# Expert weights by tanh on ScalarE, written into the rows to send

**Profiler page.** The page is one execution under the profiler, slowest core; times in us unless marked ns, Lnnn a source line. Parts: engine busy times, 40 slices in busy tenths (PEclk is TensorE's granted clock), DMA queues, the critical chain, the costliest instruction groups (busy, mean ns, idle before and its releaser), DMA issues.

```text
span 195.2 us, 3843 instructions
## 1 busy us (share of the span) xinstructions
PE 163.8 (84%) x1102; PEld 144.0 (74%) x1103; DVE 101.1 (52%) x305; ACT 106.7 (55%) x295; POOL 86.6 (44%) x91
## 2 busy tenths in 40 slices
PE   5689998999999996977935699999999999999200
PEld 5678886999988896766925569887898788898200
DVE  1777456599487999998654013323233133233013
ACT  0567939843577787693360036665656556655200
POOL 4323987672324446847887002432323324234402
PEclk9999999999999999999995769999999999999955
DMA  4899999999930000000111120111112111110054
GB/s 91 272 331 387 347 234 196 201 204 140 284 113 0 0 0 17 31 14 2 58 41 55 41 55 17 42 39 51 37 41 58 31 36 41 37 35 4 0 173 150
DMA packets 23830, 19.04 MB, mean 98 GB/s; under 512 B 3157, under 2 KB 19954, under 8 KB 23813
## 3 DMA queue, kind: packets, MB, share of 16 engines
q1 hardware_dynamic: 21536, 16.62, 35.6%
q0 software_dynamic: 1248, 2.12, 3.4%
q10 hardware_dynamic: 1029, 0.08, 0.4%
HBM read 11.45 MB, written 7.82 MB: 99 GB/s over the span
## 4 chain that ended last, share of the span: by engine, by line
PE 60%; DVE 17%; DMA 8%; issue 4%; POOL 4%; ACT 3%; DVEq 1%; SPq 1%; ACTq 0%; POOLq 0%
PE bank L1302 11%; PE bank L1016 9%; PE bank L1019 9%; PE bank L1017 8%; PE bank L1290 6%; PE bank L1239 4%; PE bank L1090 4%; PE bank L1165 3%; POOL dispatched L469 3%; DVE nM L806 3%; DMA CTX<-in_ctx_dram 3%; DMA PR<-returned 2%; DVE PR L816 2%; DVE RS L822 2%; PE bank L1081 2%
## 5 line engine op out<-in xcount | busy, mean ns | idle before, releaser
L505 POOL DMA_INDIRECT returned<-WS x23 | 22.6, 980 | 54.8 <-ACT WS L695 54.8
L994 DVE TENSOR_TENSOR HC<-SG,bank 128x256 f32<-128x256 f32 x46 | 17.3, 418 | 46.7 <-ACT SG L679 41.9
L450 POOL TENSOR_TENSOR PR<-PR,RI 128x1232 f32<-128x1232 f32 (+1 forms) x8 | 17.5, 2188 | 17.7 <-DVE RI L824 17.7
L1302 PE MATMUL bank<-W,HC 128*128 x184 | 24.6, 276 | 0.8 <-ACT HC L685 0.8
L1302 PEld LDWEIGHTS bank<-W,HC 128*128 128x128 f32 x184 | 22.4, 191 | 3.4 <-issue 1.6
L1016 PE MATMUL bank<-W_hi,XT_hi 128*128 x46 | 20.7, 449 | 0.8 <-DVE XT_lo L983 0.8
L1165 PE MATMUL bank<-VO,early 128*128 128x128 f32 (+1 forms) x160 | 20.2, 276 | 0.0
L1165 PEld LDWEIGHTS bank<-VO,early 128*128 128x128 f32 (+1 forms) x160 | 18.9, 192 | 0.0
L610 ACT ACTIVATE early<-bank 128x384 f32<-128x384 f32 (+2 forms) x24 | 11.4, 491 | 13.5 <-PE bank L1151 12.9
L1025 PE MATMUL bank<-identf 128*128 128x128 f32 x74 | 14.0, 370 | 5.6 <-DVE row_of L977 3.6
L1017 PE MATMUL bank<-W_hi,XT_lo 128*128 x46 | 18.5, 401 | 0.0
(11 more groups left out here) (161 smaller groups left out, 353.9 us busy)
## 6 DMA issues: line engine op xcount, KB each, us to landing
dispatched<-padrow SPq DMA_DIRECT2D x1, 2340.0 KB, 29.3
dispatched<-padrow SPq DMA_DIRECT2D x1, 2275.0 KB, 17.7
W<-in_L_ffn_w_dram SPq DMA_DIRECT2D x2, 1024.0 KB, 13.2
WS<-dispatched SPq DMA_DIRECT2D x23, 65.0 KB, 1.8
WS<-in_L_ffn_w_dram SPq DMA_DIRECT2D x2, 512.0 KB, 9.1
VO<-in_L_ffn_w_dram SPq DMA_DIRECT2D x2, 512.0 KB, 11.3
PR<-returned SPq DMA_DIRECT2D x4, 256.0 KB, 3.5
X<-in_x_dram SPq DMA_DIRECT2D x2, 256.0 KB, 4.7
```

The source lines that it names most:

```text
L450: nc.gpsimd.tensor_tensor(v, v, RI[:, u, h0:H].unsqueeze(2).to_broadcast([P, H - h0, J]), ALU.mult).then_inc(probs_ready, 1)
L505: gp.indirect_dma_start(returned[:, :], bass.IndirectOffsetOnAxis(RT[:, k, D:D + 1].bitcast(U32), 0), YO[:, k, :], None, bounds_check=RETU ...
L994: nc.vector.tensor_tensor(HH[:, u, cs], SG[:, u, cs], UP[u][:, cs], ALU.mult).then_inc(he_ready, 1)
L1302: last = nc.tensor.matmul(DP[:, 0:D], HT[:, u, c, :], W2[:, bass.ds(e, 1), c * P:(c + 1) * P].rearrange("p a f -> p (a f)"), start=c == 0, ...
```

**Old kernel.**

| what | value |
|---|---|
| time, median of 3 runs | 196.98 us (196.4 to 199.18) |
| time of the profiled execution | 196.97 us |
| its span, first to last instruction | 195.2 us |
| TensorE matmul busy | 163.8 us (84%) |
| VectorE busy | 101.1 us (52%) |
| ScalarE busy | 106.7 us (55%) |
| GpSimd busy | 86.6 us (44%) |
| mean granted clock of TensorE | 0.947 |

**Computes.**

```python
logits = x @ gate_w + gate_b
probs = jax.nn.softmax(logits.astype(jnp.float32), axis=-1)
top_w, top_idx = jax.lax.top_k(probs, TOP_K)            # TOP_K = 2 of 8 experts
top_w = top_w / jnp.sum(top_w, axis=-1, keepdims=True)
...
h = jax.nn.silu(jnp.einsum('td,edf->tef', x, w1)) * jnp.einsum('td,edf->tef', x, w3)
out_e = jnp.einsum('tef,efd->ted', h, w2)
out = jnp.einsum('ted,te->td', out_e, combine)
...
x = x + jnp.tanh(g_ffn[0]) * ffn(layernorm(x))
```

**Patch.** The numerators by exp with their sum, the negated maximum, the reciprocal and the write of the weights on VectorE go. ScalarE halves the second logit with a negative sign, takes tanh of half the difference, and writes both weights into the rows with `Identity`, whose scale and bias are plus or minus half of tanh(g_ffn). The writing waits, for pair 1, for the dispatches of pair 0. GpSimd's dispatch waits for the weights with a semaphore of its own. `Steps.link(x)` lets an engine count x and wait for it; `did` counts alone, `wait` waits for all that were counted.

```diff
@@ -460,6 +460,7 @@
                 if n == 0:
                     gp.wait_ge(slots_ready, i + 1)
                     gp.wait_ge(row_copied, i + 1)
+                    gp.wait_ge(weights_ready, i + 1)
                     if reuses_rows(i):
                         gp.wait_ge(rows_out, i * 64)
                         steps.did(nc.gpsimd.tensor_tensor(row_dest, row_dest, pair_step[:, :, :], ALU.add))
@@ -512,6 +513,8 @@
 
         @block.scalar
         def _(act):
+            steps = Steps(act, act_steps)
+
             for n, v in enumerate((ln_g, ln_b)):
                 act.dma_start(lng[:, n:n + 1], v.rearrange("(p a) -> p a", a=1)).then_inc(ld_vec, 16)
             act.dma_start(CTX[:, :, :], ctx_in.rearrange("b j d -> j b d")).then_inc(ld_ctx, 16)
@@ -558,6 +561,9 @@
                 if j == 0:
                     act.wait_ge(ld_gate, 32)
                     nc.scalar.activation(tg[:, :], gates[:, :], ACT.Tanh).then_inc(tg_ready, 1)
+                    act.wait_ge(tg_ready, 1)
+                    nc.scalar.activation(tg_half[:, 0:1], tg[:, 1:2], ACT.Copy, scale=0.5)
+                    steps.did(nc.scalar.activation(tg_half[:, 1:2], tg[:, 1:2], ACT.Copy, scale=-0.5))
                     act.wait_ge(ld_cvec, 32)
                     act.wait_ge(cT_ready, 1)
                     nc.scalar.activation(CN[:, :], CP[:, 0:B * J], ACT.Identity, bias=lng[:, 3:4],
@@ -629,13 +635,18 @@
 
             def weigh_choices(i):
 
-                act.wait_ge(ntop_ready, i + 1)
-                if from_(i, 1):
-                    act.wait_ge(slots_ready, i)
+                act.wait_ge(top_ready, i + 1)
+                steps.link(nc.scalar.activation(half_second[:, :], MX[:, :, 1], ACT.Copy, scale=-0.5))
                 for n in range(2):
-                    last = nc.scalar.activation(e2[:, n, :], MX[:, n, 0:2], ACT.Exp, bias=ntop[:, n:n + 1],
-                                                accum_out=esum[:, n:n + 1])
-                last.then_inc(e2_ready, 1)
+                    steps.did(nc.scalar.activation(t2[:, n:n + 1], MX[:, n, 0:1], ACT.Tanh,
+                                                   bias=half_second[:, n:n + 1], scale=0.5))
+                steps.wait()
+                if reuses_rows(i):
+                    act.wait_ge(rows_out, i * 64)
+                for k in range(2):
+                    last = nc.scalar.activation(rows_of(i)[:, :, k, D + 1:D + 2].rearrange("p t a -> p (t a)"), t2[:, :],
+                                                ACT.Identity, bias=tg_half[:, 0:1], scale=tg_half[:, k:k + 1])
+                last.then_inc(weights_ready, 1)
 
             def pair_turn(i):
                 copy_probs(2 * i - 2)
@@ -855,10 +866,12 @@
                 dve.wait_ge(logits_ready, i + 1)
                 nc.vector.tensor_tensor(LG[:, :, :], lg_ps[is_last(i)], GB[:, :].unsqueeze(1).to_broadcast([P, 2, E]), ALU.add)
                 dve.drain()
+                if from_(i, 1):
+                    dve.wait_ge(weights_ready, i)
                 for n in range(2):
                     last = nc.vector.max(MX[:, n, :], LG[:, n, :])
-                steps.link(last)
-                nc.vector.tensor_scalar(ntop[:, :], MX[:, :, 0], -1.0, None, ALU.mult).then_inc(ntop_ready, 1)
+                last.then_inc(top_ready, 1)
+                dve.wait_ge(top_ready, i + 1)
                 for n in range(2):
                     last = nc.vector.max_index(IX[:, n, :], MX[:, n, :], LG[:, n, :])
                 steps.link(last)
@@ -868,15 +881,9 @@
 
             def place(i):
 
-                dve.wait_ge(e2_ready, i + 1)
-                steps.link(nc.vector.reciprocal(esinv[:, :], esum[:, :]))
+                dve.wait_ge(rank_ready, i + 1)
                 if reuses_rows(i):
                     dve.wait_ge(rows_out, i * 64)
-
-                nc.vector.scalar_tensor_tensor(rows_of(i)[:, :, :, D + 1:D + 2].rearrange("p t k a -> p t (k a)"), e2[:, :, :],
-                                               tg[:, 1:2], esinv[:, :].unsqueeze(2).to_broadcast([P, 2, 2]), ALU.mult,
-                                               ALU.mult)
-                dve.wait_ge(rank_ready, i + 1)
                 steps.link(nc.vector.tensor_tensor(prod[:, :, :, :], pick[:, :, :, :],
                                                    rk_ps[is_last(i)].unsqueeze(2).to_broadcast([P, 2, 2, E]), ALU.mult))
                 with nc.allow_low_precision("slot numbers are whole numbers below 2^24"):
```

More of the change, by code:

```diff
@@ L169, in gated_block_kernel @@
         IX = sb("IX", [P, 2, 8], U32)
[L170 to L173, removed]
+        half_second = sb("half_second", [P, 2])
+        t2 = sb("t2", [P, 2])
+        tg_half = sb("tg_half", [P, 2])
         pick = sb("pick", [P, 2, 2, E], BF16)
@@ L260, in gated_block_kernel @@
         acc_read, before_ready = sem("acc_read"), sem("before_ready")
-        logits_ready, ntop_ready, e2_ready = sem("logits_ready"), sem("ntop_ready"), sem("e2_ready")
+        logits_ready, top_ready, weights_ready = sem("logits_ready"), sem("top_ready"), sem("weights_ready")
+        act_steps = sem("act_steps")
         picks_ready, rank_ready, slots_ready = sem("picks_ready"), sem("rank_ready"), sem("slots_ready")
```

**After the run.** Run time went up by 1.1%.

The kernel became slower: 199.34 us (median of 4 runs, 198.59 to 200.5) against 196.84 us of the kernel before beside it; the ratio is 1.0114, 95% interval 1.0069 to 1.016. The profiled execution took 198.73 us with a span of 197.0 us; VectorE is busy for 97.5 us (101.1 before), ScalarE for 108.9 (106.7), and TensorE's mean granted clock is 0.934 (0.947).

A forecast was written before the change was run, and what follows sets the result against it. The prediction took VectorE, held until GpSimd is done, to bound the stretch from about 60 to 88 us; 196.98 - 1.2 (first turn) + 1.0 (second turn) = 196.8 us, range 195.0 to 199.0 us.

The forecast's parts named there:

- first step: First expert-choosing turn: 2.42 us leave VectorE, held by GpSimd; half, 1.2 us, reaches the end.
- second step: Second turn: some 2.4 us leave VectorE, but ScalarE's wait before the copies loses them and about 1 us more.
- about 1 us more: Second turn: loss beyond the 2.4 us lost behind ScalarE's wait, entered in the sum as +1.0 us.
- The tail: Tail: GpSimd's dispatches are the limit, so weights that come earlier gain nothing.
- The strongest way to the other side: ScalarE, both turns: two tanh/exp table loads of 1283 ns each turn, 5.1 us, about 201 us; slower by over 2%: 0.08.

**Why the prediction was wrong.**

The forecast was 196.8 us, as good as no change from 196.98 us; measured were 199.34 us against 196.84 us. The main cause of the slowdown is one wait on ScalarE in the second of the two turns of the pair loop in which experts are chosen (about 60 to 88 us of the span). ScalarE has to write pair 1's weights into rows that pair 0's dispatches still read, ahead of the copies that TensorE needs, and stands for 4.33 us until the last dispatch has landed. With the same instructions and the wait and its writes moved to the end of ScalarE's turn, the kernel took 195.66 us against 196.85 us before (ratio 0.9902), where the change as it was made gave 1.0114; with only that wait added to the old kernel it took 199.80 us against 196.85 us (ratio 1.0138).

- The prediction's first step was that VectorE, held up by GpSimd, bounds these turns, that 2.42 us of it go in the first turn and that half, 1.2 us, reaches the end. The bound and the number were right: that turn took 12.18 us instead of 13.29, 1.11 us less. The reason given for the half was not, so the number is in part luck. The prediction took TensorE and ScalarE to follow so closely that the rest would be lost on them; but with the change the chain of waits still runs through VectorE for the whole of this turn. The rest was lost on VectorE itself: two other small instructions now run into GpSimd's multiplication, and take 0.67 and 1.01 us where they took 0.19 and 0.16. That is (0.67 - 0.19) + (1.01 - 0.16) = 1.33 us of the 2.42, and the 1.09 us left are what the turn gained. The prediction had itself read the hold as lasting until GpSimd is done; by that reading another such instruction can be held in the place of the one that goes.
- Its second step was that in the next turn some 2.4 us leave VectorE as well, but ScalarE waits for the earlier dispatch to land, which delays the copies by 2.4 us and two short writes, takes that turn's gain and costs about 1 us more. (The two instructions that leave VectorE there took 1.51 and 1.37 us, 2.88 us and not 2.4.) The mechanism is the one that the runs showed, and the wait was sized well: with 13 products of the identity put where TensorE stood idle, so that the clock stays up, the turn took 15.29 us, and with the wait and the writes moved away 12.67 us, so the wait and its two writes are worth 2.62 us.
- The term that failed is the "about 1 us more", for which no working was given. The turn took 17.66 us instead of 13.75, 3.91 us more. What the sum left out is TensorE's clock: the engine stood for 3.69 us, the granted clock fell from 1.00 to 0.50, and 20 products took 4.47 us instead of 2.40. Between the change and the same kernel with TensorE kept busy lie 17.66 - 15.29 = 2.37 us of the turn. The rest, 15.29 - 13.75 = 1.54 us, is the predicted 1 us and half a microsecond.
- The sum by the traces: -1.11 in the first turn, -1.08 in the second (12.67 - 13.75, what it gains without the wait), +2.62 for the wait and its writes and +2.37 for the clock: +2.80 us. The first of these turns began 0.13 us earlier, so the last variance instruction of VectorE in these turns comes 2.67 us later (90.46 - 87.79 us). The terms add up by the way they are taken; that each is what it is called rests on the experiments.
- In whole times the split is not shown. The ratios of the change and of the same kernel with TensorE kept busy differ by 1.0114 - 1.0061, or 1.0 us of 196.84, and their intervals (1.0069 to 1.016 and 1.0011 to 1.0111) overlap by almost half. That the clock has a share is shown by the turn's length, the products' length and the granted clock in the traces. That wait and clock together turn a gain of 1% into a loss of 1% is clear of the intervals.
- The tail went as foreseen: from that last variance to the first expert's input lie 23.85 us before (87.79 to 111.64) and 23.83 us with the change (90.46 to 114.29), so nothing is won there by the change.
- The strongest way to the other side was named as table loads between tanh and exp. It did not happen: there are three loads of 1283 ns, as before. The Trainium skill (ScalarE: Activation LUTs, Table sets: the hidden batching unit) lists exp and tanh in one set; the trace agrees. The kernel became slower by the wait that the prediction had in its sum, and not by its rival.

**What to carry to other kernels.**

When work moves to another engine, its waits move too, and they stand in that engine's order of work: a wait for a buffer to come free belongs behind what the other engines are waiting for. Here the same five small instructions on ScalarE gave a ratio of 0.9902 or 1.0114 by where two of them stood. A stall that leaves TensorE idle may have to be costed twice, for the wait and for the products behind it at a lower clock: here 2.62 us and 2.37 us.

**What was not expected of the hardware.**

**A hold is handed on.** Taking away the instruction that ran into GpSimd's multiplication did not free VectorE: the next one with two inputs in SBUF took its place, down to an addition of 128x8 numbers that took 1.01 us instead of 0.16. So what was won was not the time of the instructions that went, 2.42 us in the first turn, but 1.11 us.

**The loop over the experts ran differently at its start.** From the first expert's input to the end of the span the profiled execution needed 195.2 - 111.64 = 83.56 us before and 197.0 - 114.29 = 82.71 us with the change, which does not touch that loop. TensorE's stretches before, and then with the change (window us, length us, busy, granted clock, DMA share, GB/s):

```profile
112.00:114.00 2.00, 1.93 (x7) 0.78 0.30 67
114.00:116.00 2.00, 1.63 (x7) 0.50 0.26 59
```

```profile
114.00:116.00 2.00, 1.28 (x6) 1.00 0.23 58
116.00:118.00 2.00, 1.52 (x9) 1.00 0.25 67
```

The loop began at 111.64 and 114.29 us. Before, the clock fell to 0.50 in its first microseconds; with the change it stayed at 1.00. So this profiled pair of executions shows 1.8 us of difference at the end of the span where the first expert's input was 2.65 us late. In the traces of the three other kernels the clock fell to 0.50 there as before, and the loop took 83.46 to 83.83 us: the one trace of the change is the exception. Why the clock stayed up in it was not tried.
